# Product with v moved ahead of the scores and two steps behind them, with small steps moved around it

## The chip, the cores and the metric

One core of a Trainium2 chip. The metric is the device time of one launch in microseconds (us). TensorE does the matmuls, VectorE and ScalarE the elementwise work, GpSimd powers and indirect DMAs, SyncE starts the other DMAs.

## What is computed

One block of a network with modulated layer norms: attention over 8 batches of 1024 tokens of 128 features (8 query heads, one shared key and value head of 64), then a top-1 mixture of 8 experts.

```python
h = layernorm(x) * (1 + ca) + sa
xn = layer_norm(h, norm_g); q = xn @ Wq; k, v = split(xn @ Wkv)
q, k = l2norm(q) * 4, l2norm(k) * 4
out = softmax(q @ k.T) @ v                     # per batch and head
x = x + ga * layer_norm(out @ Wout, out_norm_g)
h = layernorm(x) * (1 + cb) + sb
e = argmax(h @ router.T)                       # one expert a token
x = x + gb * (relu(h @ fc[e]) ** 2 @ proj[e].T)
```

## The kernel before

The attention runs over macros M, one per tile of 128 tokens, eight per batch (m is the number within the batch), and each macro has eight steps s. Step X = 8 M + s handles one group: the scores of two chunks of 128 keys against 512 queries of one head. Around this stream each macro also does the rest of the work for one tile: normalising and projecting tile M+8 (for the next batch), transposing, projecting and gating the output of tile M-4, M-5, and routing tile M-6. Every fourth macro the choice of experts is made for four tiles (m % 4 = 1, step 7) and their places are counted (m % 4 = 2, steps 3 and 4). Behind macro 63 some macros finish the last tiles while the expert blocks (71 of them) begin; these go on alone until the end.

The order on each engine is written out by hand: every engine has its own `macro(b, par, m)` with a loop over s, and waits on semaphores. The lines that matter:

- TensorE: `scores` (L1202, four matmuls into one of two halves of ps_s) for group X+2 at step X; the product with v (L1394 with the high part of the probabilities, L1397 with the low part, 16 matmuls into ps_o) for group X-1, behind the scores. Four groups make one accumulation in ps_o; the first of the next four waits for the copy o_raw. Ahead of the scores stand the small products of a step: qkv of the next batch at step 0 (L1212, L1214), y at step 1 (L1318), the transposition of h2 at step 1 (L1327), logits at step 3 (L1330), in the first batch a transposition of expert weights at step 3 (L1349), the transpositions of o at step 5 (L1362) and of h at step 6 (L1208).
- ScalarE: at steps 1 and 5 the copy o_raw (L717), then the copies h2T (step 1), y_o (step 2), high part of v (step 3, L647, needs rq), logits and high parts of q and k (step 4, L656, L658, need qn), oT (step 6), then at step 0 the copy of qkv, then exp of group X+2 (L664), then at step 6 the copy of h (L623) and at step 0 the square for the norms (L639).
- VectorE: at each step first rest (L1065, the low part of the probabilities of group X), then at steps 1 and 5 the reciprocal of the row sums (L1073, needs o_raw), at step 1 the sums of squares ss and zz (L804, L806), at step 2 statistics, at step 3 qn (L813, needs rq), at step 4 places, h and the gated sum, at step 5 the low parts (L820, L827, L831), at step 6 statistics, at step 7 the centring and the choice.
- GpSimd, in this order: sum of o (odd; L506, needs o_raw), rq (L501, needs zz), normed o (odd; L512, needs the reciprocal), a power, in some macros the scatters of two tiles, sum and normed o (even), a power.

"Odd" is the o_raw copied at step 1, which ends the former macro's second four groups; "even" is the one copied at step 5.

Of the kernel before, what the change touches and what calls it, by code (L numbers as in the profile page):

```python
# [17 lines left out]
LOOK = 2  # L18
RING = 4
BR = 8  # L20
UP_AHEAD = 2
# [4 lines left out]
def build(nc, x, norm_g, wq, wkv, wout, out_g, router, fc, proj, c, wmod, out):  # L26
# [5 lines left out]
    TB = N // P  # L32
    NT = NB * TB
# [25 lines left out]
    with ExitStack() as ctx:  # L59
# [229 lines left out]
        def known(v, lo, hi):  # L289

            return not isinstance(v, int) or lo <= v < hi
# [318 lines left out]
        def _(act):  # L610
# [9 lines left out]
            def copy_hTa(t):  # L620
                wait(act, s_ja, t + 1)
                wait(act, s_jkv, t)
                a.copy(hT_a[:], ps_m0[:, 0:P]).then_inc(s_hT, 1)  # L623
# [81 lines left out]
            def macro(b, par, m):  # L705
                M = b * TB + m
                ta, t, r, r1, r2 = M + 9, M + 8, M - 4, M - 5, M - 6
                for s in range(NS):
                    X = M * NS + s

                    if s in (1, 5):
                        U = 2 * M - 1 if s == 1 else 2 * M
                        if known(M - (s == 1), 0, NT):
# [4 lines left out]
                                   ps_o[:, :, 0:2 * VC]).then_inc(s_ocp, 1)  # L718
                    if s == 1 and known(r2, 0, NT):
                        wait(act, s_jh, r2 + 1)  # L720
                        wait(act, s_jl, r2)
                        a.copy(h2T[:], ps_m1[:, 0:P]).then_inc(s_h2T, 1)
# [21 lines left out]
                    if s == 0 and known(t, 0, NT):  # L744
                        copy_qkv(t, m % 2)
                    if known(X + LOOK, 0, NT * NS):
                        exp_scores(X, (s + LOOK) % NS)
                    if s == 6 and known(ta, 0, NT):
                        copy_hTa(ta)
                    if s == 0 and known(t, 0, NT):  # L750
                        square_qk(t, m % 2)
                    for j in tail_turns(M, s):
# [7 lines left out]
        def _(dve):  # L760
# [291 lines left out]
            def macro(b, par, m):  # L1052
# [6 lines left out]
                for s in range(NS):  # L1059
# [6 lines left out]

                    if s in (1, 5):
                        U = 2 * M - 1 if s == 1 else 2 * M
                        if known(M - (s == 1), 0, NT):
                            um = 1 if s == 1 else 0  # L1070
                            wait(dve, s_ocp, U + 1)
                            wait(dve, s_onorm, U - 1)
                            v.reciprocal(o_rin[:, um, :], o_raw[:, um, :, 2 * DH]).then_inc(s_orin, 1)  # L1073
# [99 lines left out]
        def _(pe):  # L1173
# [124 lines left out]
            def macro(b, par, m):  # L1298
                M = b * TB + m
                ta, t, r, r1, r2 = M + 9, M + 8, M - 4, M - 5, M - 6  # L1300
                for s in range(NS):
# [5 lines left out]
                    if s == 1 and known(r1, 0, NT):  # L1307
# [12 lines left out]
                        last.then_inc(s_jy, 1)  # L1320
                    if s == 1 and known(r2, 0, NT):
                        if isinstance(b, int):
                            wait(pe, s_oT, upto(r, NT))
                            wait(pe, s_lg, r2)
                        wait(pe, s_kvcp, upto(t + 1, NT))
                        wait(pe, s_h2, r2 + 1)
                        te.transpose(ps_m1[:, 0:P], pay[:, (m - 6) % PR, 0:D], ident[:]).then_inc(s_jh, 1)  # L1327
# [26 lines left out]
                    if s == 5 and known(r, 0, NT):  # L1354
# [9 lines left out]
                        last.then_inc(s_jo, 1)  # L1364
                    if s == 6 and known(ta, 0, NT):
                        if isinstance(b, int):
# [7 lines left out]

                    if known(X + LOOK, 0, NT * NS):
                        scores(b, par, m, s)

                    if known(X - 1, 0, NT * NS):
                        s1 = (s - 1) % NS
                        m1 = (m - (s == 0)) % TB  # L1380
                        jj = s1 % 4
                        vp = par if m or s else 1 - par
                        if m1 == 0 and s1 < 4:
                            wait(pe, s_vst, TB * b + 2 * jj + 2)
                        if jj == 0:
                            wait(pe, s_ocp, 2 * M + s1 // 4)
                        wait(pe, s_rest, X)
                        for jc in range(2):
                            for it in range(HT):
# [8 lines left out]
                                                 stop=(jj == 3 and jc == 1), skip_group_check=True)  # L1398
                        last.then_inc(s_pv, 1)

                    for j in tail_turns(M, s):
# [34 lines left out]
```

## Time and profile before

| | us |
|---|---|
| median of 3 runs | 1338.16 (1337.02 to 1338.62) |
| profiled execution | 1336.39, span 1334.7 |
| TensorE busy | 1279.7 (96%) |
| VectorE busy | 1163.3 (87%) |
| ScalarE busy | 907.0 (68%) |
| GpSimd busy | 781.1 (59%) |
| mean granted TensorE clock | 0.985 of full |

The attention's full macros run from about 50 us to 1156 us, the expert blocks after that. A matmul's duration in the trace contains a modelled end, so consecutive matmuls overlap in it; what counts is the distance from one start to the next. In the timeline a row holds start, duration, engine, line, operation, shapes and count; what stands in brackets at the end is the idle time of the engine before it and what ended it.

### The profile page before, as it was taken

How to read it: one execution, taken by the hardware profiler on the slowest of the kernel's cores; microseconds unless marked ns; L12 is line 12 of the kernel's file. 1: busy time of each engine (PE TensorE's matmuls, PEld its weight loads, DVE VectorE, ACT ScalarE, POOL GpSimd, SP SyncE). 2: the span in 40 equal slices, each digit the busy share in tenths (PEclk: the TensorE clock that was granted, in tenths of full speed). 3: DMA queues.
4: the chain of work that ended last, by engine and by line, in shares of the span. 5: the costliest groups of instructions: out<-in, count | busy, mean ns of one | idle time of the engine just before them, and what ended most of it. 6: DMA issues, size and time to landing. Idle time of an engine off the chain costs nothing.

```text
span 1334.7 us, 38118 instructions
## 1 busy us (share of the span) xinstructions
PE 1279.7 (96%) x13420; PEld 968.8 (73%) x13420; DVE 1163.3 (87%) x2656; ACT 907.0 (68%) x1572; POOL 781.1 (59%) x663
## 2 busy tenths in 40 slices
PE   5699999999999999999999999999999999999997
PEld 2366777777777777777777777777777777788996
DVE  6789999999999999999999999999999889765443
ACT  4566777777767777767777777777676666556664
POOL 4534555756666666666575757575657464655444
PEclk8699999999999999999999999999999999999998
DMA  2422221212221122211121212121212011145542
GB/s 66 92 66 57 49 62 35 54 32 48 48 49 45 45 51 49 45 41 46 39 52 31 57 43 57 33 57 39 57 31 51 17 34 45 39 128 147 167 125 64
DMA packets 137754, 76.55 MB, mean 57 GB/s; under 512 B 93625, under 2 KB 131150, under 8 KB 137568
## 3 DMA queue, kind: packets, MB, share of 16 engines
q1 hardware_dynamic: 130944, 56.99, 19.3%
q0 software_dynamic: 6624, 17.12, 3.7%
q8 instruction: 112, 1.84, 0.6%
q14 instruction: 74, 0.61, 0.2%
HBM read 34.37 MB, written 19.18 MB: 40 GB/s over the span
## 4 chain that ended last, share of the span: by engine, by line
PE 60%; DVE 21%; issue 11%; POOL 4%; ACT 2%; DMA 0%; DVEq 0%; POOLq 0%; SPq 0%; ACTq 0%
PE ps_s L1202 20%; PE ps_o L1394 11%; PE ps_o L1397 10%; DVE rest L1065 8%; PE ps_s L1286 5%; PE ps_m L1212 3%; PE ps_m L1318 3%; PE ps_s L1274 3%; DVE qs L831 2%; POOL rq L501 2%; PE ps_s L1276 2%; DVE qn L813 1%; DVE ss L804 1%; PE ps_m L1362 1%; DVE st L766 1%
## 5 line engine op out<-in xcount | busy, mean ns | idle before, releaser
L664 ACT ACTIVATE probs<-ps_s 128x1024 f32<-128x1024 f32 x512 | 523.9, 1023 | 223.0 <-PE ps_s L1202 222.4
L1065 DVE TENSOR_TENSOR rest<-probs 128x1024 bf16<-128x1024 f32 x512 | 639.6, 1252 | 1.8 <-ACT probs L664 0.9
L1202 PE MATMUL ps_s<-q_T,k_T 128*128 128x512 f16 x2048 | 527.7, 380 | 6.9 <-issue 6.9
L1394 PE MATMUL ps_o<-v_hl,probs 128*128 128x129 bf16 x4096 | 520.9, 220 | 10.2 <-DVE rest L1065 6.5
L1397 PE MATMUL ps_o<-v_hl,rest 128*128 128x129 bf16 x4096 | 520.4, 220 | 0.0
L1394 PEld LDWEIGHTS ps_o<-v_hl,probs 128*128 128x128 bf16 x4096 | 398.9, 98 | 91.2 <-DVE rest L1065 28.2
L1397 PEld LDWEIGHTS ps_o<-v_hl,rest 128*128 128x128 bf16 x4096 | 401.1, 98 | 50.7 <-issue 0.3
L506 POOL TENSOR_TENSOR o_sum<-o_raw 128x256 f32<-128x256 f32 x128 | 141.2, 1103 | 261.8 <-ACT o_raw L717 261.2
L1202 PEld LDWEIGHTS ps_s<-q_T,k_T 128*128 128x128 f16 x2048 | 192.4, 100 | 132.9 <-issue 10.0
L501 POOL TENSOR_TENSOR rq<-zz,power 128x10 f32<-128x10 f32 x64 | 176.1, 2752 | 48.7 <-DVE zz L806 48.7
L486 POOL DMA_INDIRECT routed_rows<-pay,dest_i x64 | 99.5, 1555 | 55.6 <-issue 55.3
L556 POOL TENSOR_TENSOR rs<-zz,power 128x1 f32<-128x1 f32 x64 | 77.4, 1210 | 83.9 <-DVE zz L774 82.7
L512 POOL TENSOR_TENSOR o_all<-o_sum,o_rin 128x256 f32<-128x256 f32 x128 | 114.4, 893 | 5.7
L486 POOL DMA_INDIRECT out_dram<-qkv,tok_i x71 | 70.1, 987 | 71.2 <-DVE qkv L1047 64.4
L497 POOL TENSOR_TENSOR rs<-ve,power 128x2 f32<-128x2 f32 (+1 forms) x78 | 85.6, 1097 | 19.4 <-DVE ve L774 19.2
L1286 PE MATMUL ps_s<-pj_T,probs 128*128 x568 | 79.7, 284 | 0.1
L1274 PE MATMUL ps_s<-hT,fc_sb 128*128 128x128 bf16 x568 | 75.0, 223 | 3.8 <-DVE hT_lo L1034 2.9
L1212 PE MATMUL ps_m<-wq_sb,hT_a 128*128 128x512 f32 x128 | 74.9, 668 | 3.9 <-ACT hT_a L623 3.9
L717 ACT COPY o_raw<-ps_o 128x516 f32<-128x516 f32 x128 | 74.5, 582 | 2.7 <-PE ps_o L1397 2.7
L630 ACT COPY qkv<-ps_m 128x512 f32<-128x512 f32 x64 | 37.4, 584 | 57.0 <-PE ps_m L1212 57.0
L1276 PE MATMUL ps_s<-hT_lo,fc_sb 128*128 128x128 bf16 x568 | 74.6, 217 | 0.0
L813 DVE TENSOR_TENSOR qn<-qkv,rq 128x576 f32<-128x576 f32 x64 | 70.6, 1103 | 1.7 <-POOL rq L501 1.6
(180 smaller groups left out, 1578.0 us busy)
## 6 DMA issues: line engine op xcount, KB each, us to landing
q_T<-routed_rows SPq DMA_DIRECT2D x71, 194.0 KB, 2.5
x_in<-in_L_attn_x_dram SPq DMA_DIRECT2D x64, 64.0 KB, 2.4
x_res<-in_L_attn_x_dram SPq DMA_DIRECT2D x64, 64.0 KB
pay<-mod_rows SPq DMA_DIRECT2D x64, 64.0 KB, 3.3
pj_in<-n_L_ffn_expert_proj_dram SPq DMA_DIRECT2D x8, 256.0 KB, 3.9
fc_sb<-in_L_ffn_expert_fc_dram SPq DMA_DIRECT2D x8, 256.0 KB, 4.1
routed_rows<-filler SPq DMA_DIRECT2D x8, 194.0 KB, 3.8
rows_f<-mod_rows SPq DMA_DIRECT2D x8, 192.0 KB, 3.7
```

The costliest lines, as they stand in the source:

```text
L486: return g.indirect_dma_start(dst, bass.IndirectOffsetOnAxis(ap=idx, axis=0), src, None, **bounds)
L501: g.tensor_tensor(rq[:], zz[:, 0:NQK + 1], power[:, 0:NQK + 1], ALU.pow).then_inc(s_rq, 1)
L506: g.tensor_tensor(o_sum[:], o_raw[:, um, :, 0:DH], o_raw[:, um, :, DH:2 * DH], ALU.add).then_inc(s_osum, 1)
L512: g.tensor_tensor(o_all[:, uh, :, hh * DH:(hh + 1) * DH], o_sum[:], o_rin[:, um, :].rearrange("p (t o) -> p t o", o=1).broadcast_to([P, HT ...
L664: a.activation(probs[:, k % RING, :], ps_s[:, k % 2, :, :].rearrange("p k n -> p (k n)"), ACT.Exp).then_inc(s_exp, 1)
L1065: v.tensor_tensor(rest[:, s % RING, :], pr, top(pr), ALU.subtract).then_inc(s_rest, 1)
L1202: last = te.matmul(ps_s[:, s2 % 2, jc, :], k_T[:, kp, part, ch * P:(ch + 1) * P], q_T[:, kp, half, h, :], start=(part == 0), stop=(part == 1))
L1212: te.matmul(ps_m0[:, 0:INNER], hT_a[:], wq_sb[:], start=True, stop=True).then_inc(s_jq, 1)
L1274: te.matmul(ps_s[:, 0, j % 2, c4 * P:(c4 + 1) * P], wc, top(hT[:, j % 2, :]), start=(n == 0), stop=False)
L1286: last = te.matmul(ps_s[:, 1, j % 2, 0:D], act2[:, j % 2, c4 * P:(c4 + 1) * P], wd[:, c4 * D:(c4 + 1) * D], start=(c4 == 0), stop=(c4 == H ...
L1394: te.matmul(o, top(probs[:, s1 % RING, :])[:, cols_], vv, start=(jj == 0 and jc == 0 and it % 2 == 0), stop=False, skip_group_check=True)
L1397: last = te.matmul(o, rest[:, s1 % RING, cols_], vv, start=False, stop=(jj == 3 and jc == 1), skip_group_check=True)
```

## The change

- A constant TRAIL = 2: at step X TensorE does the product with v of group X-2 instead of X-1, and it stands ahead of the scores of group X+2 instead of behind them.
- The transposition of h2 (TensorE) and its copy (ScalarE) move from step 1 to step 2; the transposition of h from step 6 to step 7, and its copy from step 6, behind the exponential, to step 7, ahead of it.
- The reciprocals on VectorE move from steps 1 and 5 to 2 and 6.
- ScalarE's square of step 0 stands ahead of that step's exponential.

```diff
+TRAIL = 2
...
-                    if s == 1 and known(r2, 0, NT):
+                    if s == 2 and known(r2, 0, NT):
                         wait(act, s_jh, r2 + 1)
                         wait(act, s_jl, r2)
                         a.copy(h2T[:], ps_m1[:, 0:P]).then_inc(s_h2T, 1)
...
                         copy_qkv(t, m % 2)
+                        square_qk(t, m % 2)
+                    if s == 7 and known(ta, 0, NT):
+                        copy_hTa(ta)
                     if known(X + LOOK, 0, NT * NS):
                         exp_scores(X, (s + LOOK) % NS)
-                    if s == 6 and known(ta, 0, NT):
-                        copy_hTa(ta)
-                    if s == 0 and known(t, 0, NT):
-                        square_qk(t, m % 2)
...
-                    if s in (1, 5):
-                        U = 2 * M - 1 if s == 1 else 2 * M
-                        if known(M - (s == 1), 0, NT):
-                            um = 1 if s == 1 else 0
+                    if s in (2, 6):
+                        U = 2 * M - 1 if s == 2 else 2 * M
+                        if known(M - (s == 2), 0, NT):
+                            um = 1 if s == 2 else 0
                             wait(dve, s_ocp, U + 1)
...
-                    if s == 1 and known(r2, 0, NT):
+                    if s == 2 and known(r2, 0, NT):
                         if isinstance(b, int):
                             wait(pe, s_oT, upto(r, NT))
...
-                    if s == 6 and known(ta, 0, NT):
+                    if s == 7 and known(ta, 0, NT):
                         if isinstance(b, int):
                             wait(pe, s_qcp, t + 1)
...
-                    if known(X + LOOK, 0, NT * NS):
-                        scores(b, par, m, s)
-
-                    if known(X - 1, 0, NT * NS):
-                        s1 = (s - 1) % NS
-                        m1 = (m - (s == 0)) % TB
+                    if known(X - TRAIL, 0, NT * NS):
+                        s1 = (s - TRAIL) % NS
+                        m1 = (m - (s < TRAIL)) % TB
                         jj = s1 % 4
-                        vp = par if m or s else 1 - par
+                        vp = par if m or s >= TRAIL else 1 - par
...
-                        wait(pe, s_rest, X)
+                        wait(pe, s_rest, X - TRAIL + 1)
...
                         last.then_inc(s_pv, 1)
+
+                    if known(X + LOOK, 0, NT * NS):
+                        scores(b, par, m, s)
```

## Rows read from the trace of the kernel before

**Rows 1.** Busy time by stretch: bounds, length, engines with counts, clock, DMA.

```profile
335.90:475.00 139.10, 138.42 (x1455) 102.58 (x1453) 133.00 (x287) 100.20 (x169) 88.63 (x65) 1.00 0.21 46
```

**Rows 2.** Timeline of TensorE: starts of the qkv product, macros 28 to 52.

```profile
546.04 1.08 PE L1212 MATMUL ps_m<-wq_sb,hT_a 128*128 128x512 f32 x2
563.15 1.08 PE L1212 MATMUL ps_m<-wq_sb,hT_a 128*128 128x512 f32 x2
580.26 1.08 PE L1212 MATMUL ps_m<-wq_sb,hT_a 128*128 128x512 f32 x2
598.29 1.08 PE L1212 MATMUL ps_m<-wq_sb,hT_a 128*128 128x512 f32 x2
615.45 1.08 PE L1212 MATMUL ps_m<-wq_sb,hT_a 128*128 128x512 f32 x2
...
963.85 1.08 PE L1212 MATMUL ps_m<-wq_sb,hT_a 128*128 128x512 f32 x2
```

**Rows 3.** Timeline of TensorE, macro 30, steps 5 to 7.

```profile
591.66 0.60 PE L1362 MATMUL ps_m<-ident,o_all 128*128 128x128 f32 x4
592.10 1.03 PE L1202 MATMUL ps_s<-q_T,k_T 128*128 128x512 f16 x4
592.97 0.22 PE L1394 MATMUL ps_o<-v_hl,probs 128*128 128x129 bf16 x1
...
594.03 1.03 PE L1202 MATMUL ps_s<-q_T,k_T 128*128 128x512 f16 x4
595.17 0.23 PE L1394 MATMUL ps_o<-v_hl,probs 128*128 128x129 bf16 x1
...
596.09 1.03 PE L1202 MATMUL ps_s<-q_T,k_T 128*128 128x512 f16 x4
597.37 0.23 PE L1394 MATMUL ps_o<-v_hl,probs 128*128 128x129 bf16 x1 [0.25 <-DVE rest L1065]
```

**Rows 4.** Timeline of TensorE and ScalarE in the first batch, macro 3, step 1.

```profile
114.43 1.03 PE L1202 MATMUL ps_s<-q_T,k_T 128*128 128x512 f16 x4
115.22 0.58 ACT L717 COPY o_raw<-ps_o 128x516 f32<-128x516 f32 x1
115.85 0.23 PE L1394 MATMUL ps_o<-v_hl,probs 128*128 128x129 bf16 x1 [0.39 <-ACT o_raw L717]
```

**Rows 5.** Timeline of TensorE: y product, transposition of h2, scores, macro 32.

```profile
618.36 1.11 PE L1318 MATMUL ps_m<-wout_sb,oT 128*128 128x128 f32 x8
619.30 0.27 PE L1327 MATMUL ps_m<-ident,pay 128*128 128x128 f32 x1
619.41 0.81 PE L1202 MATMUL ps_s<-q_T,k_T 128*128 128x512 f16 x3
```

**Rows 6.** Timeline of ScalarE and TensorE in macro 28.

```profile
557.28 0.60 PE L1362 MATMUL ps_m<-ident,o_all 128*128 128x128 f32 x4
557.49 0.58 ACT L717 COPY o_raw<-ps_o 128x516 f32<-128x516 f32 x1
```

**Rows 7.** Timeline of VectorE and GpSimd, macro 28; the last row is macro 30.

```profile
550.34 0.18 DVE L1073 RECIPROCAL o_rin<-o_raw 128x4 f32<-128x4 f32 x1 [0.45 <-ACT o_raw L717]
551.36 1.22 DVE L1065 TENSOR_TENSOR rest<-probs 128x1024 bf16<-128x1024 f32 x1
551.52 2.88 POOL L501 TENSOR_TENSOR rq<-zz,power 128x10 f32<-128x10 f32 x1 [0.40 <-DVE zz L806]
554.62 1.17 DVE L813 TENSOR_TENSOR qn<-qkv,rq 128x576 f32<-128x576 f32 x1
559.85 1.09 DVE L831 TENSOR_TENSOR qs<-qn,qs 128x512 f16<-128x512 f32 x1
...
595.49 0.68 DVE L831 TENSOR_TENSOR qs<-qn,qs 128x512 f16<-128x512 f32 x1
```

**Rows 8.** Timeline around the end of attention.

```profile
1155.68 1.03 PE L1202 MATMUL ps_s<-q_T,k_T 128*128 128x512 f16 x4
...
1158.58 1.23 DVE L1065 TENSOR_TENSOR rest<-probs 128x1024 bf16<-128x1024 f32 x1
1160.78 1.11 PE L1318 MATMUL ps_m<-wout_sb,oT 128*128 128x128 f32 x8
```

## The prediction

> **What bounds the kernel now.** I read the views in this order: busy time by stretch, TensorE's timeline, the waits and VectorE's timeline around the places where TensorE stands still, then ScalarE and GpSimd around the same places.
>
> A full batch in the middle takes 139.1 us, of which TensorE is busy 138.4 us, at a granted clock of 1.00, and VectorE 133.0 us [rows 1]. So TensorE sets the pace, and VectorE is close behind. The share hides short stops, so I went by start times. The product for qkv begins each macro: the five starts of [rows 2] are 17.11, 17.11, 18.03 and 17.16 us apart, 69.41 us for four macros, and the last of these rows gives 17.41 us a macro over 24 of them (546.04 to 963.85). Macros come in fours, because the choice of experts is made every fourth; undisturbed ones last 17.11 us, and the fourfold pattern adds about 1.0 us, of which some 0.2 us are the extra products of the group.
>
> Where it is lost: in an undisturbed step the product with v starts 0.87 us after the scores (592.10 to 592.97). At 594.03 it takes 1.14 us and at 596.09 1.28 us [rows 3]. These are 0.27 and 0.41 us of standing still, for rest (the low part of the probabilities, VectorE), which is late after the group's place work. That is 0.68 us in four macros. In the first batch it is more: at 114.43 the scores begin, the product with v follows after 1.42 us instead of 0.87, held by the copy o_raw that ScalarE ends at 115.80 [rows 4].
>
> **The change, part by part.** I write S(X) for the scores of group X, PV(X) for its product with v, E(s) for the small products of step s.
>
> *Order on TensorE.* Before: E(s), S(X+2), PV(X-1), E(s+1), S(X+3). After: S(X+2), E(s+1), PV(X-1), S(X+3). The two-step trail sounds like a whole step more, but S and PV alternate as before; the only thing that changed places is E, which now stands ahead of the PV instead of behind it. Nothing is computed more or less. Each PV therefore gets just E more time for its rest: 1.13 us for the PV ahead of which the qkv products now stand, 0.94 us for the one after it (the y product, 618.36 to 619.30 [rows 5]), 0.44 us at step 5, little or nothing elsewhere. The ring of four probability buffers adds no wait: exp(X+2) needs PV(X-2), and that stands just ahead of the S(X+2) for which it waits anyway.
>
> *The stops for rest.* The larger stop, 0.41 us at 597.37, is at the PV ahead of the qkv products; it gets 1.13 us and vanishes. The other, 0.27 us, is one PV earlier and gets nothing, since the transposition of h moves from step 6 to step 7. What is late next is VectorE itself: the product qn (step 3), after it the high parts on ScalarE, exp(6) and the copy o_raw at step 5, which PV(4) needs. In the macro after the place work that chain has no room left, so part of the 0.68 us only moves there. I keep about half: 0.35 us in four macros, bounds 0 and 0.68.
>
> *Small f32 products behind scores.* The eight matmuls of y take 0.94 us, the transposition behind them, the same shape, 0.11 us for one (619.30 to 619.41) [rows 5]: 8 x 0.11 is 0.88, so about 0.05 us is lost at the start of the block. I read it as the first f32 weight load, too long to hide behind a 0.06 us matmul of PV. Behind the last matmul of S (0.216 us) it would hide. The qkv block starts the same way. Two blocks x 0.05 = 0.1 us a macro, 0.4 us in four; bounds 0 and 0.4.
>
> *o_raw.* The copy takes 0.58 us and PV follows 0.05 us after its end (115.22 + 0.58 = 115.80, PV at 115.85) [rows 4]. With ScalarE free it begins about 0.27 us after the last matmul of PV (oT's transpositions follow that matmul at 557.28, so it is at 557.22, and the copy starts at 557.49 [rows 6]). Sum 0.90 us; between the last matmul of one PV and the first of the next with only S between there is 0.06 + 0.86 = 0.92 us. So the cover that E(5) gave (0.44 us) is gone at the even copy, and the handoff fits with 0.02 us to spare if ScalarE is not late. At the odd copy the transposition of h2 (0.11 us), moved to step 2, is left between. In the first batch there is no y product, and the copy is late because exp(2) and the square stand ahead of it; with the square ahead of the exponential the stop of 0.55 us goes.
>
> *VectorE.* It waits 0.45 us for o_raw at the reciprocal (550.34) in two of four macros; the reciprocal a step later removes this. What is late next is rq on GpSimd: o_raw (odd) comes some 0.35 us later counted from S(2), the sum behind it too, and rq takes 2.88 us from 551.52 [rows 7]. Now rq ends at 554.40 and VectorE begins qn at 554.62. In the new order rq should end between 0.6 us earlier (its start still bound to zz, which no longer waits for the square) and 0.2 us later. The even norm on GpSimd moves behind the reciprocal of step 6 and out of the way of the low parts of q, which last 1.09 us in one macro (559.85) and 0.68 us in another (595.49) [rows 7]. Both give VectorE 0.2 to 0.8 us in a quiet macro; I count this as what keeps it from taking back the gain, not as a gain.
>
> On the last point the rows show that rq starts 0.16 us into a rest (551.36, 1.22 us) and ends 1.82 us after it. The Trainium skill (SBUF — State Buffer, Who interferes with whom) says that a VectorE instruction with two SBUF inputs and a GpSimd instruction that reads SBUF exclude each other, and the one that starts second stands still. The trace agrees for rq and rest (2.88 = 1.06 blocked + 1.82). By that rule the odd sum is held in whichever quiet macros it comes second, which is rival C below if it is most of them (1345); without it the sum stays at 1324.
>
> *Other moved instructions.* The transposition of h a step later has its input earlier than needed; its copy on ScalarE, now ahead of exp at step 7, ends some 0.4 us before the qkv product wants it: nothing, and 0.1 to 0.3 us a macro if ScalarE is late there. The transposition of h2 a step later gives its input 0.9 us more; some single stops in 48 macros go, about 1 us in all. No DMA and no queue of SP is moved past anything; GpSimd's program is unchanged and only its inputs come at other times.
>
> *Sum.* Macros 5 to 55, 12.75 times four: (0.35 + 0.4) x 12.75 = 9.6 us. First batch: stops of 0.55 us at the odd copy and about as much at steps 5 and 7 in four macros, 6 us in all, of which VectorE's own work leaves about 3.5. Single stops 1. End of attention: the last scores begin at 1155.68 [rows 8]; 0.87 us for them and three PVs of about 0.91 us (592.97 to 594.03 less the transposition of h, some 0.12 [rows 3]) end near 1159.3. The last rest ends at 1159.81, and TensorE stands still until then; the y product, which starts at 1160.78 [rows 8], now fills this: 0.6 us. Together 14.7 us. Since half of it is a balance of three engines that are nearly full, I take 14. The profiled execution has 1336.39 us, giving 1322.4; the median of the three runs is 1338.16, 1.8 us higher, and the prediction for the median is 1324.
>
> **Rivals.**
> *A: PE order gives nothing in the steady macros* (chance 0.15). The weight load isn't what the 0.05 us is, and VectorE's lateness only moves to PV(4). For it: VectorE's work in four macros, 69.4 less two waits of 0.45, is 68.5, within 0.1 us of TensorE's. Then only first batch, single stops and end are left: 5 us, 1333.
> *B: full gain* (0.15). Both 0.68 and 0.4 us in four macros and all of the first batch: 13.8 + 5 + 1.6 = 20, 1318. VectorE's freed 0.2 to 0.8 us speak for it.
> *C: slower* (0.10). The odd sum would begin within about 0.1 us of the start of rest(2), on either side. If it begins inside and is held to the end, as rq was from 551.52 [rows 7], rq starts after it and may meet the next rest; qn slips from 554.62, high parts, exp(6) and o_raw slip with it, and PV(4), no longer covered by E(5), stops in every macro. It decides from a slip of 0.5 us in quiet macros; at a slip of 0.8 us it costs 0.3 x 51 = 15 us against the 8 that remain: 1345.
> *D: the change does not move time* (0.05), stops for o_raw of 0.13 us twice a macro (13 us) eat what the rest gives: 1337. The 0.02 us of spare room at the even copy speak for it, the 0.11 us behind the odd one against it.
>
> **How the numbers follow.** Forecast 0.55 (1320 to 1329), A 0.15, B 0.15, C 0.10, D 0.05. This kernel can be told from no change at about 0.2%, 2.7 us. Faster by more: forecast, B and nearly all of A, 0.83; within: D and a little of A, 0.07; slower 0.10. The range reaches over B's centre and A: 1315 to 1334.
>
> **What the profile would show.** Right: no stop ahead of the PV before the qkv products; a quiet macro of 17.0 us instead of 17.11, with the y block at 0.89 us; a macro of four near 68.6 us; no wait of the reciprocal for o_raw; VectorE waiting for rq in quiet macros instead. Wrong: the y block still 0.94 us from its first matmul to the next product; a stop of PV(4) for o_raw in quiet macros, with rq ending more than 7.9 us after S(2); VectorE's four macros longer than 68.6 us through more collisions with GpSimd.

## The result and the profile after

The changed kernel takes 1320.22 us, median of 4 runs (1318.95 to 1321.35); the kernel before took 1337.59 in the same session. The ratio is 0.9871, with a 95% interval of [0.9856, 0.9887]. That is 17.4 us less; the prediction said 14 less and 1324 us, with 1315 to 1334 as its range. The profiled execution took 1318.95 us.

The page of the changed kernel, part 1:

```profile
PE 1268.1 (96%) x13420; PEld 978.2 (74%) x13420; DVE 1150.7 (87%) x2656; ACT 917.8 (70%) x1572; POOL 767.2 (58%) x663
```

The shares of busy time are what they were, though the span is 1.3% shorter. They can't show this change: gaps of 0.05 us between two matmuls lie under their modelled ends. The start times show it. TensorE's timeline, starts of the qkv product in macros 28 to 32 (answers to [rows 2]):

```profile
535.80 1.02 PE L1212 MATMUL ps_m<-wq_sb,hT_a 128*128 128x512 f32 x2
552.73 1.02 PE L1212 MATMUL ps_m<-wq_sb,hT_a 128*128 128x512 f32 x2
569.67 1.02 PE L1212 MATMUL ps_m<-wq_sb,hT_a 128*128 128x512 f32 x2
586.92 1.02 PE L1212 MATMUL ps_m<-wq_sb,hT_a 128*128 128x512 f32 x2
604.50 1.02 PE L1212 MATMUL ps_m<-wq_sb,hT_a 128*128 128x512 f32 x2
```

The distances are 16.93, 16.94, 17.25 and 17.58 us: 68.70 for four macros instead of 69.41. The forecast for the four was 68.66. A quiet macro (one that the choice of experts and the place work don't disturb, such as 28 and 29) lost 0.17 us, not 0.1.

From here on a macro's period is taken from the scores just ahead of its qkv product to those just ahead of the next. Macro 30 is the one with the place work and macro 31 the one behind it, and every fourth macro is like them. By these starts the whole span divides as follows:

| stretch | before | after | gain | forecast |
|---|---|---|---|---|
| launch to macro 1 | 74.35 | 74.48 | -0.1 | 0 |
| macros 1 to 4 (first batch) | 69.84 | 64.66 | 5.2 | 3.5 |
| macros 5 to 55 | 887.17 | 876.99 | 10.2 | 9.6, and 1 for single stops |
| macros 56 to 63 | 124.32 | 122.85 | 1.5 | not counted |
| last scores to the end | 179.0 | 178.2 | 0.8 | 0.6 |
| span | 1334.7 | 1317.2 | 17.5 | 14.7, taken as 14 |

**The small products.** TensorE's timeline of the changed kernel, macro 32, the product with v behind the qkv block (which began at 604.50, above), then the y and the logits blocks with theirs (answers to [rows 5]):

```profile
605.58 0.22 PE L1391 MATMUL ps_o<-v_hl,probs 128*128 128x129 bf16 x1
...
607.35 1.05 PE L1318 MATMUL ps_m<-wout_sb,oT 128*128 128x128 f32 x8
608.24 0.22 PE L1391 MATMUL ps_o<-v_hl,probs 128*128 128x129 bf16 x1
...
611.90 0.28 PE L1330 MATMUL ps_m<-routerT,h2T 128*128 128x8 f32 x2
612.04 0.22 PE L1391 MATMUL ps_o<-v_hl,probs 128*128 128x129 bf16 x1
```

And the kernel before, what stood behind its qkv block (which began at 615.45, [rows 2]) and its logits in macro 32:

```profile
616.59 1.03 PE L1202 MATMUL ps_s<-q_T,k_T 128*128 128x512 f16 x4
...
622.96 0.34 PE L1330 MATMUL ps_m<-routerT,h2T 128*128 128x8 f32 x2
623.15 1.02 PE L1202 MATMUL ps_s<-q_T,k_T 128*128 128x512 f16 x4
```

From the start of a block to the start of what follows: qkv 1.14 before and 1.08 after, y 0.94 and 0.89, logits 0.19 and 0.14. Three blocks, 0.05 to 0.06 us each, 0.16 together: nearly the whole 0.17 us of a quiet macro. The transpositions of o take 0.44 us both before and after.

TensorE's weight loads have rows of their own (PEld). The loads of the y block, macro 32, before and then after:

```profile
618.30 0.97 PEld L1318 LDWEIGHTS ps_m<-wout_sb,oT 128*128 128x128 f32 x8
...
607.14 1.08 PEld L1318 LDWEIGHTS ps_m<-wout_sb,oT 128*128 128x128 f32 x8
```

The first load starts with the matmul ahead of the block: 0.06 us before the block's first matmul in the old order (618.30 and 618.36), 0.21 us before it in the new one (607.14 and 607.35). One such load lasts 0.19 us, so in the old order it is still running when the block starts, and in the new one it is done. The extra time shows between the first and the second matmul of the block, 0.16 us apart instead of 0.11. A load of the transpositions of o lasts 0.14 us, and they lose nothing.

**The first batch.** ScalarE and TensorE in macro 3, steps 0 and 1 (answers to [rows 4]):

```profile
109.53 0.68 ACT L640 ACTIVATE sq<-qkv 128x576 f32<-128x576 f32 x1
...
111.39 1.03 PE L1202 MATMUL ps_s<-q_T,k_T 128*128 128x512 f16 x4
111.60 0.58 ACT L718 COPY o_raw<-ps_o 128x516 f32<-128x516 f32 x1
112.25 0.22 PE L1391 MATMUL ps_o<-v_hl,probs 128*128 128x129 bf16 x1
```

The product with v follows the scores after 0.86 us instead of 1.42: the square is done 0.47 us before the next exponential, and the copy isn't late.

**What is late now.** TensorE, ScalarE and GpSimd in macro 31 (the one after the place work), steps 3 to 6:

```profile
594.20 2.88 POOL L502 TENSOR_TENSOR rq<-zz,power 128x10 f32<-128x10 f32 x1 [0.42 <-DVE zz L806]
...
597.11 0.35 ACT L648 ACTIVATE v_hl<-qkv,rq 128x64 bf16<-128x64 f32 x1 [1.57 <-POOL rq L502]
597.37 1.00 ACT L665 ACTIVATE probs<-ps_s 128x1024 f32<-128x1024 f32 x1
598.27 0.15 ACT L735 COPY lg<-ps_m 128x8 f32<-128x8 f32 x1
...
597.13 1.03 PE L1202 MATMUL ps_s<-q_T,k_T 128*128 128x512 f16 x4
598.52 0.63 PE L1362 MATMUL ps_m<-ident,o_all 128*128 128x128 f32 x4 [0.37 <-issue]
...
600.20 0.58 ACT L718 COPY o_raw<-ps_o 128x516 f32<-128x516 f32 x1
...
599.89 1.03 PE L1202 MATMUL ps_s<-q_T,k_T 128*128 128x512 f16 x4
600.84 0.23 PE L1391 MATMUL ps_o<-v_hl,probs 128*128 128x129 bf16 x1
```

The transposition of o should start at 597.99 (597.13 + 0.86) and starts at 598.52: it overwrites ps_m1, whose logits ScalarE copies only at 598.27 to 598.42, behind an exponential that itself stands behind the high part of v, which waited 1.57 us for rq. The row names only "issue"; that it is this copy was settled by experiment 7. The chain starts on VectorE: rq itself waited 0.42 us for zz, and ends 8.18 us after the start of S(2), where it ended 7.75 us after it before the change and 7.17 us in a quiet macro. Then the product with v at 600.84 is 0.08 us late, held by o_raw until 600.78. In macro 30 there is a third stop, 0.17 us, at 585.13, for the rest that held the product with v 0.27 us before. So the stops come to 0.17 + 0.53 + 0.08 = 0.78 us in four macros, against 0.68 before. The stop of 0.41 us ahead of the qkv products is gone, and the time that it gave up was lost again in the next macro, where rq is later by 0.43 us. I read the two as one: while TensorE stood there, VectorE caught up (experiment 9 shows such an exchange).

**VectorE and GpSimd.** GpSimd and VectorE, macro 28 and then macro 29 (answers to [rows 7]):

```profile
541.31 0.73 POOL L507 TENSOR_TENSOR o_sum<-o_raw 128x256 f32<-128x256 f32 x1 [3.22 <-ACT o_raw L718]
541.35 1.78 DVE L1065 TENSOR_TENSOR rest<-probs 128x1024 bf16<-128x1024 f32 x1
542.00 2.95 POOL L502 TENSOR_TENSOR rq<-zz,power 128x10 f32<-128x10 f32 x1
...
558.18 1.22 DVE L1065 TENSOR_TENSOR rest<-probs 128x1024 bf16<-128x1024 f32 x1
558.25 1.73 POOL L507 TENSOR_TENSOR o_sum<-o_raw 128x256 f32<-128x256 f32 x1 [3.36 <-ACT o_raw L718]
559.94 1.96 POOL L502 TENSOR_TENSOR rq<-zz,power 128x10 f32<-128x10 f32 x1
560.89 1.23 DVE L1065 TENSOR_TENSOR rest<-probs 128x1024 bf16<-128x1024 f32 x1
```

The odd sum meets rest(2) at either side, as rival C said. In macro 28 the sum comes first and the rest is stretched to 1.78; rq then starts within that rest and takes 2.95. In macro 29 the rest comes first and the sum is stretched to 1.73, but rq starts 0.54 us after the rest's end and takes only 1.96. rq ends at 544.95 and at 561.90, which is 7.17 and 7.18 us after the start of S(2) (537.78 and 554.72). In both macros the sum, the rest and what rq has left to do run one after the other: 3.64 and 3.72 us from the start of the first of them to the end of rq. The collision costs about the same whichever comes first: the shorter rq makes up for the later sum, and that is what rival C left out. Before the change rq ended 7.22 us after S(2), so nothing was lost.

### The profile page after: what moved, and what is told of

Read it like the earlier page. It is cut to its first block, busy times and chain, and to the rows that moved or that the text cites. A ratio compares the mean times of both kernels' runs of the same rounds, so it can differ in the third digit from the quotient of the medians.

```text
span 1317.2 us, 38118 instructions
## 1 busy us (share of the span) xinstructions
PE 1268.1 (96%) x13420; PEld 978.2 (74%) x13420; DVE 1150.7 (87%) x2656; ACT 917.8 (70%) x1572; POOL 767.2 (58%) x663
## 3 DMA queue, kind: packets, MB, share of 16 engines
q0 software_dynamic: 6624, 17.12, 3.8%
## 4 chain that ended last, share of the span: by engine, by line
PE 79%; DVE 11%; issue 6%; POOL 1%; ACT 1%; DMA 0%; DVEq 0%; POOLq 0%; SPq 0%; ACTq 0%
PE ps_s L1202 27%; PE ps_o L1391 15%; PE ps_o L1394 14%; PE ps_s L1286 5%; DVE rest L1065 4%; PE ps_m L1318 4%; PE ps_m L1212 3%; PE ps_s L1274 3%; PE ps_s L1276 2%; PE ps_m L1362 2%; DVE qn L813 1%; PE ps_m L1214 1%; DVE ss L804 1%; DVE st L766 1%; DVE qs L831 1%
## 5 line engine op out<-in xcount | busy, mean ns | idle before, releaser
L507 POOL TENSOR_TENSOR o_sum<-o_raw 128x256 f32<-128x256 f32 x128 | 152.6, 1192 | 285.6 <-ACT o_raw L718 285.0
L1202 PEld LDWEIGHTS ps_s<-q_T,k_T 128*128 128x128 f16 x2048 | 180.0, 98 | 128.8 <-issue 8.8
L502 POOL TENSOR_TENSOR rq<-zz,power 128x10 f32<-128x10 f32 x64 | 163.1, 2549 | 33.7 <-DVE zz L806 33.3
L513 POOL TENSOR_TENSOR o_all<-o_sum,o_rin 128x256 f32<-128x256 f32 x128 | 101.8, 795 | 68.2 <-DVE o_rin L1073 36.5
L1318 PEld LDWEIGHTS ps_m<-wout_sb,oT 128*128 128x128 f32 x512 | 66.8, 192 | 8.5
```

The lines of the kernel that those rows point to most:

```text
L502: g.tensor_tensor(rq[:], zz[:, 0:NQK + 1], power[:, 0:NQK + 1], ALU.pow).then_inc(s_rq, 1)
L507: g.tensor_tensor(o_sum[:], o_raw[:, um, :, 0:DH], o_raw[:, um, :, DH:2 * DH], ALU.add).then_inc(s_osum, 1)
L1202: last = te.matmul(ps_s[:, s2 % 2, jc, :], k_T[:, kp, part, ch * P:(ch + 1) * P], q_T[:, kp, half, h, :], start=(part == 0), stop=(part == 1))
L1318: last = te.matmul(ps_m0[:, 0:D], oT[:, j, :], wout_sb[:, j, :], start=(j == 0), stop=(j == INNER // P - 1))
```

## The experiments

The times are medians, and the ratios stand against the kernel before. Each edit is on the changed kernel, except the first.

**1. The order alone, on the kernel before.**

```diff
-                    if known(X + LOOK, 0, NT * NS):
-                        scores(b, par, m, s)
...
-                    if known(X - 1, 0, NT * NS):
+                    if known(X - TRAIL, 0, NT * NS):
...
+                    if known(X + LOOK, 0, NT * NS):
+                        scores(b, par, m, s)
```

> The kernel before with only TensorE's order changed (PV(X-2) ahead of S(X+2)); transpositions, reciprocals and square stay where they were. Theory 1 (the order itself pays: small f32 products behind scores 0.17 us a macro, and more time for rest): most of the 17 us, but the transposition of h2 at step 1 and of h at step 6 now come too early for their inputs in the macros after the choice, and give about 0.5 to 1 us back in two of four macros: 1326 to 1331, quiet macro near 16.94 us. Theory 2 (the moves on ScalarE and VectorE pay, the order only makes room): within 3 us of before, 1335 or more.

1372.51 us, ratio 1.0262 [1.0245, 1.0279]: 35 us slower. Theory 1 had named both stops that follow, but at 0.5 to 1 us in two of four macros, and had expected a gain. VectorE and TensorE of this kernel in macro 31, step 1:

```profile
615.61 1.21 DVE L1066 TENSOR_TENSOR rest<-probs 128x1024 bf16<-128x1024 f32 x1
616.74 0.34 DVE L1080 SCALAR_TENSOR_TENSOR pay<-t_f,rs,rows_f 128x128 f32<-128x128 f32 x1
...
615.49 1.05 PE L1319 MATMUL ps_m<-wout_sb,oT 128*128 128x128 f32 x8
617.23 0.30 PE L1328 MATMUL ps_m<-ident,pay 128*128 128x128 f32 x1 [0.69 <-DVE pay L1080]
```

The y block ends 0.89 us after 615.49, at 616.38, and the transposition of h2 starts at 617.23, waiting for `pay`, which VectorE makes only behind a rest. The new order puts E(1) ahead of a product with v, 0.9 us earlier, and h2's input isn't ready that early. Such stops come to 42 us over the kernel, 0.5 to 1.9 us in three macros of four. Another 13 us stand ahead of the transposition of h, which asks for its input 0.9 us earlier too. A quiet macro lasts 17.00 us here, so the gain in the small blocks is there and is buried.

**2. All moves, but the old order on TensorE.** The product with v of X-1 behind the scores again.

```diff
-                    if known(X - TRAIL, 0, NT * NS):
...
                     if known(X + LOOK, 0, NT * NS):
                         scores(b, par, m, s)
+                    if known(X - 1, 0, NT * NS):
```

> All of the change but TensorE's order: PV(X-1) stays behind S(X+2), while transpositions, reciprocals and the square stand at their new places. Theory 1: quiet macro stays 17.11 us; the first batch gains about 0.5 us a macro at the odd copy, VectorE's wait of 0.45 us for o_raw goes; together 3 to 5 us, 1333 to 1335. Theory 2: 1325 or less.

1328.24 us, ratio 0.9925 [0.9909, 0.9942]. The quiet macro is at 17.12 us again, so its 0.17 us come from the order and from nothing else. Four macros take 69.08, and the first batch 16.5 us a macro against 17.5 before and 16.2 with the order. The moves are worth 10 us by themselves (ratio 0.9925); the order is worth 8.0 with them (1328.24 to 1320.22) and costs 35 without them.

**3. The reciprocals back at steps 1 and 5.**

```diff
-                    if s in (2, 6):
-                        U = 2 * M - 1 if s == 2 else 2 * M
+                    if s in (1, 5):
+                        U = 2 * M - 1 if s == 1 else 2 * M
```

> The changed kernel with the reciprocals back at steps 1 and 5. o_raw (odd) now lands 3.45 us after S(2) and rest(1) ends at 2.7, so VectorE waits about 0.75 us in each quiet macro. Theory 1 (VectorE has room in quiet macros, little in the macros after the choice): the wait is absorbed in part, 1 to 4 us slower than the changed kernel, 1321 to 1324. Rival (VectorE is the bound over four macros): 0.75 us x 26 quiet macros and more, 10 to 20 us slower, 1330 or more.

1334.22 us, ratio 0.9972 [0.9962, 0.9982]: 14 us of the 17 are gone. VectorE's groups by line, changed kernel:

```profile
L831 DVE TENSOR_TENSOR qs<-qn,qs 128x512 f16<-128x512 f32 x64 | 44.8, 701 | 0.2 <-ACT qs L659 0.2
L1073 DVE RECIPROCAL o_rin<-o_raw 128x4 f32<-128x4 f32 x128 | 21.6, 169 | 0.6
```

and with the reciprocals back:

```profile
L831 DVE TENSOR_TENSOR qs<-qn,qs 128x512 f16<-128x512 f32 x64 | 58.2, 909 | 0.2 <-ACT qs L659 0.2
L1073 DVE RECIPROCAL o_rin<-o_raw 128x4 f32<-128x4 f32 x128 | 21.8, 170 | 22.0 <-ACT o_raw L718 21.8
```

VectorE waits 21.8 us for o_raw, and the low part of q costs 13.4 us more. GpSimd and VectorE in macro 29 of this kernel show the second:

```profile
574.99 0.68 POOL L513 TENSOR_TENSOR o_all<-o_sum,o_rin 128x256 f32<-128x256 f32 x1
...
575.13 1.10 DVE L831 TENSOR_TENSOR qs<-qn,qs 128x512 f16<-128x512 f32 x1
```

The low part starts inside the even norm and is held until 575.67; what is left of it takes 0.56 us. With the reciprocal at step 6 the norm can't start before VectorE has finished the low parts. The quiet macros are still 16.94: 9 of the 14 us are in macro 30 and its like, behind the choice of experts (18.02 against 17.25, 12 times), and 2 in macro 2 (18.15 against 16.14). VectorE carries its lateness there; a quiet macro has room for it. That is why a mechanism that acts in every macro is paid for in one of four. The run doesn't part the wait for o_raw from the collision, so how the 14 us divide between them is open.

**4. The square back behind the exponential.**

```diff
                         copy_qkv(t, m % 2)
-                        square_qk(t, m % 2)
...
                         exp_scores(X, (s + LOOK) % NS)
+                    if s == 0 and known(t, 0, NT):
+                        square_qk(t, m % 2)
```

> The changed kernel with the square behind the exponential of step 0. It then runs from about 2.0 to 2.7 us after S(2); the odd o_raw is ready to start at 2.86 there, and at 1.98 in the first batch, where there is no y product. Theory 1: nothing in steady macros, 0.5 us a macro lost in the first four or five at the odd copy: 1 to 3 us slower, 1321 to 1323. Rival (the square decides zz, rq and with them qn everywhere): 5 us or more slower.

1326.21 us, ratio 0.9914 [0.9897, 0.9930]: 6 us, more than theory 1 expected. Macros 1 to 4 take 66.95 us instead of 64.66 (2.3 us): the stop of 0.56 us ahead of the product with v at the odd copy is back in each of them. Macro 30 takes 17.45 instead of 17.25, with its like 2.1 us over macros 8 to 55, and quiet macros stay at 16.94, so the square doesn't decide qn everywhere, as the rival had it. From the last scores to the end the profiled execution took 180.4 us instead of 178.2, at a mean granted clock of 0.96 instead of 0.98. That this is the square's is not shown: this stage took 180.7 at 0.96 in experiment 8 and 180.5 at 0.97 in experiment 9, and in both the square stands ahead of the exponential.

**5. The transposition of h2 and its copy back at step 1.**

```diff
-                    if s == 2 and known(r2, 0, NT):
+                    if s == 1 and known(r2, 0, NT):
                         wait(act, s_jh, r2 + 1)
...
-                    if s == 2 and known(r2, 0, NT):
+                    if s == 1 and known(r2, 0, NT):
                         if isinstance(b, int):
                             wait(pe, s_oT, upto(r, NT))
```

> The changed kernel with the transposition of h2 and its copy back at step 1. In the changed kernel the h2 rows are ready 1.5 us after S(2) in quiet macros, 2.3 in the macro of the place work and 3.1 in the one behind it, and TensorE would want them at 1.8. Theory (the new order needs this move): nothing in quiet macros, 0.5 and 1.3 us in the two others, if VectorE is late by itself; 1.8 us x 12 = 20 us slower than the changed kernel, near 1340. Rival (VectorE makes up for it, since a stop of TensorE lets it catch up): 5 us slower or less.

1336.56 us, ratio 0.9990 [0.9981, 1.0000]: 16 us. TensorE, macro 31:

```profile
598.24 1.05 PE L1318 MATMUL ps_m<-wout_sb,oT 128*128 128x128 f32 x8
600.52 0.30 PE L1327 MATMUL ps_m<-ident,pay 128*128 128x128 f32 x1 [1.24 <-DVE pay L1079]
```

The stop is 1.4 us (598.24 + 0.89 to 600.52) here and 0.6 in macro 30. This is the largest single piece of the first experiment's loss, in the otherwise finished kernel.

**6. The y product behind the product with v, all else as changed.**

```diff
                         last.then_inc(s_pv, 1)
+                    if s == 1 and known(r1, 0, NT):
+                        wait(pe, s_oT, r1 + 1)
...
                     if known(X + LOOK, 0, NT * NS):
                         scores(b, par, m, s)
```

> The changed kernel with the y product at step 1 behind PV(X-2) instead of behind S, so that its first f32 weight load again follows a short matmul. Theory (that weight load is what costs 0.05 us a block): the distance of the first two y matmuls goes from 0.109 back to 0.164 us, the quiet macro from 16.94 to 17.00 us, 3 us slower over 59 macros, if the 0.94 us less for one rest cost nothing. Rival (the quiet macro became shorter for another reason): distance and macro unchanged.

1326.53 us, ratio 0.9917 [0.9901, 0.9934]. TensorE in macro 32:

```profile
612.58 1.11 PE L1395 MATMUL ps_m<-wout_sb,oT 128*128 128x128 f32 x8
613.52 1.03 PE L1202 MATMUL ps_s<-q_T,k_T 128*128 128x512 f16 x4
```

The same eight matmuls take 0.94 us again, from their start to the scores, where they took 0.89 behind the scores (607.35 to 608.24 above). Quiet macros last 16.99 to 17.00 instead of 16.94. So the 0.05 us belong to what stands ahead of the block, as the prediction read them. Over macros 8 to 55 the quiet ones add 24 x 0.05 = 1.2 us. The rest, 12 x 0.46 = 5.5 us, is in macro 31 and its like (18.05 against 17.59): a stop of 0.26 us for rest comes back at the product that y no longer covers, and 0.67 us stand ahead of the transposition of o instead of 0.53.

**7. The logits copied at step 3, ahead of the high part of v.**

```diff
-                    if s == 3 and known(t, 0, NT):
-                        high_v(t, m % 2, 1 - par, m, NS * TB * b)
-                    if s == 4 and known(r2, 0, NT):
+                    if s == (4 if final(b) and m == 3 else 3) and known(r2, 0, NT):
...
+                    if s == 3 and known(t, 0, NT):
+                        high_v(t, m % 2, 1 - par, m, NS * TB * b)
```

> The changed kernel with ScalarE's copy of the logits at step 3, ahead of the high part of v, instead of step 4. In the changed kernel TensorE stops 0.53 us ahead of the transpositions of o in the macro behind the place work, because these overwrite the bank of the logits and their copy stands behind rq, high part of v and exp(5). Theory 1 (two chains end there at the same time; the other is qn, high parts, exp(6), o_raw, PV(4)): this stop goes, and PV(4) stops for o_raw instead; macro 31 stays near 17.59 us, no change beyond 1 us. Rival (only the logits hold it): 0.53 us x 12 = 6 us faster, 1314.

1320.50 us, ratio 0.9871 [0.9854, 0.9887]: no change. The stop ahead of the transpositions of o is gone, and macro 31 is 17.58 us long, because 0.63 us now stand ahead of PV(4), where there were 0.08. The two chains ran side by side, and the one that the prediction had named (qn, the high parts, exp(6), o_raw, PV(4)) was less than 0.1 us behind the other.

**8. As 7, and the high parts of q and k at step 5, behind o_raw.**

```diff
                                    ps_o[:, :, 0:2 * VC]).then_inc(s_ocp, 1)
+                    if s == 5 and known(t, 0, NT):
+                        high_parts(t, m)
...
-                    if s == 4 and known(t, 0, NT):
-                        high_parts(t, m)
```

> As the kernel with the logits copied at step 3, and the high parts of q and k on ScalarE at step 5 behind the copy o_raw instead of step 4. Both chains that hold PV(4) are cut. Theory 1: macro 31 falls from 17.59 to about 17.0 us; up to 7 us faster than the changed kernel, 1313 to 1316, less if VectorE (68.3 us of work in four macros of 68.7) then takes over. Rival (VectorE's total already sets four macros): no gain beyond 2 us, the stop shows elsewhere.

1314.05 us, ratio 0.9821 [0.9805, 0.9837]: 6 us less than the changed kernel, and the fastest of all. ScalarE and TensorE, macro 31:

```profile
594.79 0.35 ACT L648 ACTIVATE v_hl<-qkv,rq 128x64 bf16<-128x64 f32 x1 [1.52 <-POOL rq L502]
...
597.21 0.59 ACT L718 COPY o_raw<-ps_o 128x516 f32<-128x516 f32 x1 [0.25 <-PE ps_o L1394]
...
594.80 1.03 PE L1202 MATMUL ps_s<-q_T,k_T 128*128 128x512 f16 x4
595.67 0.60 PE L1362 MATMUL ps_m<-ident,o_all 128*128 128x128 f32 x4
```

The transposition of o follows the scores after 0.87 us, the copy o_raw starts 0.25 us after its input, and macro 31 is a quiet one of 16.94. Four macros take 68.05, and macros 1 to 4 take 63.76 instead of 64.66. The high parts at step 5 without the copy of the logits at step 3 were not run.

**9. The transposition of h and its copy back at step 6, the copy behind the exponential.**

```diff
-                    if s == 7 and known(ta, 0, NT):
+                    if s == 6 and known(ta, 0, NT):
                         if isinstance(b, int):
                             wait(pe, s_qcp, t + 1)
```

> The changed kernel with the transposition of h and its copy back at step 6. In the macro of the place work h is made at 12.05 us after S(2) and TensorE would want it at 11.5; elsewhere it is ready at 10.4 to 11.5. Theory: the new order needs this move in one macro of four; 0.6 us there, of which it would have stopped 0.16 for rest anyway: 5 us slower than the changed kernel, 1325. Rival (nothing, as the next stop is at PV(5) in either case): 1320 to 1321.

1321.37 us, ratio 0.9873 [0.9857, 0.9890]: 1 us, which can't be told from nothing. TensorE in macro 30:

```profile
583.84 1.03 PE L1202 MATMUL ps_s<-q_T,k_T 128*128 128x512 f16 x4
585.48 0.30 PE L1208 MATMUL ps_m<-ident,h_a 128*128 128x128 f32 x1 [0.61 <-DVE h_a L798]
```

There is a stop of 0.78 us (583.84 + 0.86 to 585.48), so this macro takes 17.87 instead of 17.25. But macro 31 takes 16.94 instead of 17.59: while TensorE stood, VectorE came through its place work, and the 0.61 us of macro 31 weren't needed. A stop was moved from one macro to the next at the same price.

**10. The two edits of 8 with the moves, but the old order on TensorE.**

```diff
+                    if s == 5 and known(t, 0, NT):
+                        high_parts(t, m)
...
+                    if known(X - 1, 0, NT * NS):
```

> All moves of the changed kernel and the two of the fastest version so far (logits copied at step 3, high parts at step 5), but with TensorE's order of before: PV(X-1) behind S(X+2). Theory (the order gives 0.17 us a macro through the weight loads, and keeps the stops for rest away, which no move on ScalarE can): quiet macro 17.12 us, 0.3 to 0.4 us of stops for rest in four macros remain, 1324 to 1328, 10 to 14 us slower than the version with the order. Rival (with ScalarE's chains cut the order no longer matters): 1318 or less.

1326.43 us, ratio 0.9917 [0.9901, 0.9934], 12.4 us slower than 8. The quiet macro is 17.12. Without the order the two edits bring 1.8 us (1328.24 to 1326.43), which can't be told from nothing, since the two ratios' intervals (0.9909 to 0.9942 and 0.9901 to 0.9934) overlap; with it they bring 6.2. The order leaves room that only they make usable.

**11. As 8, with VectorE's place work behind the rest of step 5.**

```diff
+                    if s == 5:
+                        if m % 4 == 2 and known(r2, 3, NT + 1):
+                            grp = group_of(b, m)
+                            wait(dve, s_jr, grp + 1)
```

> The fastest version so far with VectorE's place work behind the rest of step 5 instead of step 4. The last stop in the macro of the place work, 0.16 us at PV(5), waits for that rest, which the place work delays by 1.4 us. Theory: the stop goes, 17.24 to about 17.1 us in one macro of four, 0 to 2 us faster, 1312 to 1314. Rival (the low parts and with them the next rests become late, or h is late for its transposition): same or up to 4 us slower.

1332.97 us, ratio 0.9968 [0.9956, 0.9981]: 19 us slower than 8, and a miss. It was meant to remove the last stop, 0.16 us in macro 30. TensorE and GpSimd, macros 30 and 31:

```profile
589.46 0.30 PE L1209 MATMUL ps_m<-ident,h_a 128*128 128x128 f32 x1 [0.82 <-DVE dest_i L1124]
597.90 0.30 PE L1328 MATMUL ps_m<-ident,pay 128*128 128x128 f32 x1 [0.86 <-DVE pay L1079]
...
592.56 1.78 POOL L487 DMA_INDIRECT routed_rows<-pay,dest_i  x1 [0.31 <-issue]
```

Two things hang on the destinations that I had not followed: the transposition of h reuses the tile of ps_m from which the places are read, and GpSimd's scatters stand ahead of the sum of o and of the power that h2 needs. Both stops, 0.98 and 1.02 us, are larger than the one that was to go.

**12. The order and the transpositions only.** The reciprocals back (as in 3) and the square back (as in 4).

```diff
-                        square_qk(t, m % 2)
...
-                    if s in (2, 6):
+                    if s in (1, 5):
```

> TensorE's order and the two moved transpositions, with reciprocals at steps 1 and 5 and the square behind the exponential as before. Theory (the transpositions are what the order alone lacked; reciprocals and square cost what they cost singly, 14 and 6 us): 1334 to 1341, and the 42 us of stops ahead of the transposition of h2 that the order alone had are gone. Rival (the parts hang together, and without all four the order loses): 1350 or more.

1334.74 us, ratio 0.9979 [0.9970, 0.9989]. With 1, 3, 4 and the changed kernel this gives the ladder: order alone 1372.5; with the transpositions 1334.7; with the square too 1334.2; with the reciprocals instead of the square 1326.2; with both 1320.2. With the reciprocals at their old steps the square is worth 0.5 us, which can't be told from nothing (1334.74 and 1334.22), and with them moved 6.0; the reciprocals are worth 8.5 us without the square's move and 14.0 with it.

## Why the prediction was right, point by point

**The order.** Right, and the larger stop for rest is gone as forecast. The term that failed in size is the 0.35 us, "about half" of the rest's 0.68, that the four macros were to gain: nothing of it came, and 0.78 us of stops stand in place of 0.68, a loss of 0.1. The weight-load term was mis-sized the other way: 0.4 us in four macros, and 4 x 0.17 = 0.68 measured, since the logits are a third such block (0.19 to 0.14) and the gain of each is nearer 0.06 than 0.05. 0.35 + 0.4 was the forecast and 0.71 the result (69.41 to 68.70): 0.68 less 0.1, and about 0.1 in single delays of 0.03 us or less in macros 30 and 31 of the kernel before. That the sum of the four macros came out is luck: one term was 0.45 too high, the other 0.28 too low.

**The weight load.** Right as read; 6 shows it directly: same block, same neighbours but the one ahead of it. That the load is what takes the 0.05 us fits the rows of the loads above, 0.19 us long and started only 0.06 us ahead of the block's first matmul; no experiment changed the load alone. What is shown is that the cost follows the instruction ahead.

**What is late next.** The chain to PV(4) was named and is there (7), but another, rq, high part of v, exp(5), copy of the logits, transposition of o, reaches TensorE first. I had not looked at who overwrites the logits' tile. One sign that I had named for being right didn't come: in quiet macros VectorE doesn't wait for rq, since in macro 29 rq is done at 561.90 and the rest ahead of qn only at 562.12.

**o_raw.** Right: in quiet macros the even copy fits and the distance from scores to product stays 0.86 us. Rival D is out.

**The reciprocals and the square.** The rows were read rightly (no wait for o_raw now, the low part of q at a mean of 0.70 us where it was 0.91), and I counted them "not as a gain" but as what keeps VectorE from taking the gain back. 3 and 12 bear this out and put a size on it that the text didn't: 14 us. Whoever had taken the prediction's terms as separable would have kept the order and dropped these.

**The moved transpositions.** "Nothing" for h is right within what can be told (9). "Some single stops, about 1 us" for h2 is wrong as the price of that move: 16 us (5). The sum didn't suffer only because the move is part of the change. The step that failed is the one that gave E(s) for free: E now stands ahead of the PV, so each input of E is wanted about 0.9 us earlier, and I counted the PV's gain and not the inputs' loss.

**First batch.** 5.2 against 3.5. The stops ahead of the product with v came to 5.8 us in macros 1 to 4, as read; I had let VectorE take back 2.5, and stops of 1.0 are left (0.33 in each of three macros). The other 0.35 are not stops, and the qkv block alone gives 4 x 0.06 of them. Macros 56 to 63 (1.5 us) were left out of the sum. These 1.7 and 1.5 us, and the 0.7 us that I took off the sum of 14.7, are why the whole came to 17.4 and not to 14.

**The SBUF rule and rival C.** The rows of macros 28 and 29 above show the collision. The Trainium skill (SBUF — State Buffer, Who interferes with whom) says that the one that starts second stands still; for the sum and the rest the trace agrees (1.73 for the sum, 1.78 for the rest, against 0.73 and 1.22). For the power it agrees only one way. rq stands still when it begins inside a rest, but a rest that begins inside rq isn't held: in macro 29 rq runs from 559.94 to 561.90, and the rest at 560.89 takes 1.23 us. All 56 rests that begin inside rq in this kernel take 1.22 to 1.23 us, and those that meet nothing on GpSimd mostly 1.21 or 1.22. What made C wrong is its step from a later sum to a later rq: rq, starting behind the rest and not within it, takes 1.96 us instead of 2.88.

## What to carry to other kernels

When a block is moved ahead of a long one, price both sides: whoever waits behind the block gains its length, and every input of the block is wanted earlier by the length of the one it passed; the order alone cost 35 us here and was worth 8 with its inputs' steps moved along. On engines that are nearly full, don't add up the parts: the same edit was worth nothing that can be told or 6 us, depending on which other one stood beside it. And once a stop is found, look for the chain just behind it before removing the first: one edit gave 0, the pair 6 us.

## What the runs showed of the hardware that was not expected

- A block that begins with an f32 weight load takes 0.05 to 0.06 us less behind a 512-column matmul (0.216 us apart) than behind a 129-column one (0.06 us apart): y 0.89 and 0.94, qkv 1.08 and 1.14, logits 0.14 and 0.19 us. The four transpositions of o (0.44 us both ways) don't show it; their loads last 0.14 us, those of the three blocks 0.19.
- GpSimd's power on 10 columns, rq, takes 1.96 us where it begins after a rest and 2.88 to 2.95 where it begins inside one. The end is the same, 7.17 and 7.18 us after the start of S(2), because the sum, the rest and rq run one after the other in either order. A rest that begins inside rq isn't held by it (1.22 to 1.23 us, 56 times).
- VectorE's `qs` subtraction takes 0.68 us alone and 1.10 beside GpSimd's norm; 13.4 us of VectorE's time over the kernel went by the moving of the reciprocal, an instruction of 0.17 us.
